# Transformer layer with top-2 experts on one core: two result rows per token, separate diagonal maxima, float16 projection

**Profile.** One profiled execution on the slowest core, in us unless ns is written; L12 is line 12 of the kernel. 1 busy time (PEld: TensorE's weight loads), 2 busy tenths in 40 slices (PEclk: granted clock), 3 DMA queues, 4 the chain that ended last, 5 costly groups with the idle time before them and its releaser, 6 DMA issues.

```text
span 1996.8 us, 46385 instructions
## 1 busy us (share of the span) xinstructions
PE 1809.7 (91%) x17118; PEld 1034.3 (52%) x17118; DVE 1589.9 (80%) x4431; ACT 993.2 (50%) x1330; POOL 818.0 (41%) x825
## 2 busy tenths in 40 slices
PE   5778889898999899989998999899999998999986
PEld 2233435454554455545453545454545677778664
DVE  7999979787988798879877987888898386655665
ACT  1467555554655465546554655465555533222311
POOL 1012144324324432344243424342434388777644
PEclk8688999999999999999999999899999999999998
DMA  4245531203021302121212121212113588999897
GB/s 137 85 161 171 189 79 30 76 2 92 18 57 44 89 22 56 46 85 27 57 46 79 34 65 36 73 39 66 39 44 111 147 119 142 141 174 135 179 269 226
DMA packets 219450, 183.99 MB, mean 92 GB/s; under 512 B 142544, under 2 KB 190168, under 8 KB 218080
## 3 DMA queue, kind: packets, MB, share of 16 engines
q1 hardware_dynamic: 192448, 144.77, 28.3%
q0 software_dynamic: 26592, 36.00, 9.7%
q10 hardware_dynamic: 192, 0.26, 0.1%
HBM read 57.82 MB, written 70.44 MB: 64 GB/s over the span
## 4 chain that ended last, share of the span: by engine, by line
PE 53%; DVE 16%; SPq 10%; DMA 6%; issue 5%; POOL 4%; ACT 4%; another core or an unknown queue 1%; POOLq 0%; ACTq 0%; DVEq 0%
PE pair L1824 15%; PE pair L1809 8%; PE pair L1787 5%; PE pair L1763 5%; DVE pair L1271 4%; PE pair L1848 3%; PE pair L1868 3%; PE pair L1737 3%; SPq L674 3%; POOL sum L958 3%; DVE max_part L1265 3%; PE pair L1895 3%; SPq L657 2%; SPq L658 2%; ACT arena L1081 2%
## 5 line engine op out<-in xcount | busy, mean ns | idle before, releaser
L1081 ACT ACTIVATE arena<-pair 128x1024 f32<-128x1024 f32 (+1 forms) x640 | 574.2, 939 | 301.3 <-PE pair L1787 275.8
L1271 DVE CUSTOM_DVE_ANT_0 pair<-pair,mask 128x512 f32<-128x512 f32 (+3 forms) x1024 | 472.5, 520 | 65.4 <-PE pair L1763 51.1
L1824 PE MATMUL pair<-feat_parts,ffn_sb 128*128 128x512 f16 x1536 | 387.9, 389 | 9.0 <-DMA feat_parts<-rows 6.8
L895 POOL TENSOR_SCALAR_AFFINE_SELECT arena<-arena 128x512 f32<-128x512 f32 x256 | 164.4, 656 | 544.4 <-ACT arena L1081 544.1
L1265 DVE TENSOR_REDUCE max_part<-pair 128x2 f32<-128x1024 f32 x256 | 312.6, 1221 | 35.0 <-PE pair L1763 21.9
L1809 PE MATMUL pair<-arena,v_sb 128*32 128x256 f32 (+1 forms) x5120 | 316.5, 372 | 5.2 <-issue 1.7
L1763 PE MATMUL pair<-arena 48*128 48x512 f16 (+3 forms) x1536 | 213.8, 344 | 65.9 <-ACT arena L1081 25.6
L958 POOL DMA_INDIRECT sum<-arena,feat x142 | 228.6, 1610 | 86.3 <-issue 37.6
L1787 PE MATMUL pair<-arena 50*128 50x256 f16 (+1 forms) x2560 | 217.6, 269 | 25.8 <-ACT arena L1081 6.7
L964 POOL TENSOR_TENSOR hidden<-silu_h,hidden 128x512 f16<-128x512 f32 x128 | 151.9, 1200 | 195.8 <-ACT hidden L1114 194.4
L1824 PEld LDWEIGHTS pair<-feat_parts,ffn_sb 128*128 128x128 f16 x1536 | 135.0, 99 | 182.8 <-issue 45.1
(11 more groups left out here) (204 smaller groups left out, 2145.6 us busy)
## 6 DMA issues: line engine op xcount, KB each, us to landing
arena<-parts SPq DMA_DIRECT2D x380, 64.0 KB, 2.3
sum<-feat_parts SPq DMA_DIRECT2D x9, 1024.0 KB, 6.5
rows<-x SPq DMA_DIRECT2D x8, 1024.0 KB, 5.5
x_sb<-x SPq DMA_DIRECT2D x16, 512.0 KB, 6.4
sum<-norm SPq DMA_DIRECT2D x14, 512.0 KB, 3.3
ffn_parts<-hidden SPq DMA_DIRECT2D x8, 768.0 KB, 4.3
arena<-ffn_parts SPq DMA_DIRECT2D x8, 768.0 KB
x_sb<-ffn_w SPq DMA_DIRECT2D x6, 768.0 KB, 5.8
```

What stands on the lines that cost most here:

```text
L895: gp.affine_select(p, p, [[0, GH], [1, P]], ALU.is_ge, 0.0, 0, -1).then_inc(masked, 1)
L1081: sc.activation(to[:, :, lo:QC], of[:, :, lo:QC], ACT.Exp, scale=SCALE / QK_SCALE ** 2).then_inc(exp_done, 1)
L1271: last = vec.tensor_tensor_reduce(scored, scored, mask[:, 512 - nk:], scale=1.0, scalar=NEG, op0=ALU.add, op1=ALU.max, accum_out=max_part[ ...
L1824: last = mm(to[:, 0:512], w_up[s][W_PART[i]][:, f, m * RH + h * P:m * RH + (h + 1) * P], feat_parts[:, A_PART[i], f, c * 512:(c + 1) * 512 ...
```

**Old kernel.**

| | before |
|---|---|
| time, median of 3 runs | 2000.88 us (1993.92 to 2008.52) |
| profiled execution: time / span | 1998.73 us / 1996.8 us |
| TensorE busy | 1809.7 us (91%) |
| VectorE busy | 1589.9 us (80%) |
| ScalarE busy | 993.2 us (50%) |
| GpSimd busy | 818.0 us (41%) |
| plain reductions of maxima, line 1265, 256 of 1221 ns | 312.6 us of VectorE |
| transposes of the attention output, line 1725 from o_tok | 18.0 us of TensorE |
| value projection, line 1749, 384 float16 matmuls | 43.6 us of TensorE |
| chain that ended last | TensorE 53%, VectorE 16%, SyncE's queue 10%, DMA 6% |

**Task.**

```python
# x: (8, 1024, 256) float32; 16 heads of 16; 8 experts, 2 for each token
h = layernorm(x) * (1 + ca) + sa
q, k, v = split(h @ w_qkv)                      # per head
p = softmax(where(causal, q @ k.T / 16, -1e30)) # 1024 x 1024 per head
x = x + ga * ((p @ v) @ w_o)
h = layernorm(x) * (1 + cb) + sb
shared = (silu(h @ w1.T) * (h @ w2.T)) @ w3.T
scores = sigmoid(h @ router_w.T)
top2 = top_k(scores + expert_bias, 2)
routed = sum over the two experts e of scores[e] * ((silu(h @ w12a[e].T) * (h @ w12b[e].T)) @ w3e[e].T)
x = x + gb * (shared + routed)
```

**Modification.**

- **Maxima.** The chunks are cut anew: seven of nine per head pair hold only scores below the diagonal and are reduced as before; two hold the eight 128 x 128 diagonal blocks. These two ScalarE copies from PSUM to one of three buffers in SBUF, GpSimd masks them there, and VectorE reduces them. The buffers come out of the ring of exponentials, which goes from eight to five.
- **Projection.** ScalarE and GpSimd split the attention output into a float16 high and low part, DMA transposes it, and TensorE does three float16 products with the split weights in place of float32.
- **Routed results.** Each token has two rows of one table, one for each choice; the indirect transfer writes its row without adding. The tables are no longer zeroed. The base is stored by itself and added when the output is made. A tile's write waits for the tile before it; before, an add waited for the tile two before.
- ORDER_OF and BANK_OF (which PSUM bank each step takes) are written anew.

```diff
-RING = 8
+RING = 5
+ARENA = 8
 MAX_CHUNKS = (
-    (((3, 0, 512, 0),), 24),
...
-    (((0, 0, 128, 0), (2, 0, 384, 128)), 3),
...
-    (((6, 512, 384, 0), (4, 512, 128, 384)), 17),
+    (((7, 0, 512, 0),), 0, 1, 512),
+    (((7, 896, 128, 0), (5, 640, 128, 128), (6, 768, 128, 256), (4, 512, 128, 384)), 1, 10, 128),
+    (((6, 0, 512, 0),), 20, 1, 512),
+    (((7, 512, 384, 0), (1, 0, 128, 384)), 2, 1, 128),
+    (((5, 0, 512, 0),), 10, 1, 512),
+    (((1, 128, 128, 0), (3, 384, 128, 128), (2, 256, 128, 256), (0, 0, 128, 384)), 9, 10, 128),
+    (((4, 0, 512, 0),), 30, 1, 512),
+    (((6, 512, 256, 0), (2, 0, 256, 256)), 22, 3, 256),
+    (((5, 512, 128, 0), (3, 0, 384, 128)), 14, 1, 128),
 )
+DIAG_AT = (1, 5)
+COPIES = 3
...
-    sum_dram = [nc.dram_tensor(f"sum{p}", [B * T + ROWS, D], F32).ap() for p in range(2)]
+    base_dram = nc.dram_tensor("base", [B * T, D], F32).ap()
+    slot_dram = nc.dram_tensor("slots", [TOPK * (B * T + ROWS), D], F32).ap()
...
+            def turn_o(f, c):                                    # SyncE
+                sp.wait_ge(o_low, f * O_SPLIT + c + 1)
...
+                for t in range(2 * c, 2 * c + 2):
+                    sp.dma_start_transpose(o_feat[:, :, :, t * P:(t + 1) * P].rearrange("p a f n -> p (a f) n"),
+                                           rows16[:, t, 0:2 * D]).then_inc(o_in[c // 2], 16)
...
             def load_sums(m):
...
-                for p in range(2):
-                    sp.dma_start((halves_a, halves_b)[p][c], sum_v[p][m // 2][:, half_rows(m), :]).then_inc(sums_in[c], 16)
+                of = own_v if m >= 2 * B - 2 else slot_v[m // 2]
+                sp.dma_start(both[c], of[:, half_rows(m), :, :]).then_inc(sums_in[c], 16)
...
-                    elif kind == "zero":
-                        sp.wait_ge(zeros_made, 1)
...
+            def select_max(b, g, p):                             # GpSimd
+                n = at_diag(b, g, p)
+                pool.wait_ge(diag_copied, n)
+                some = copy_of(n).rearrange("p (q n) -> p q n", n=P)
+                gp.affine_select(some, some, [[0, 2 * 4], [-1, P]], ALU.is_ge, NEG, 0, 1).then_inc(diag_masked, 1)
+
+            def o_rest(f, c):
+                pool.wait_ge(o_high, f * O_SPLIT + c + 1)
+                t = slice(2 * c, 2 * c + 2)
+                gp.tensor_tensor(rows16[:, t, D:2 * D], o_tok[:, t, :], rows16[:, t, 0:D], ALU.subtract).then_inc(o_low, 1)
...
             def add_tile(i):
-                pool.wait_ge(part_done, 16 * 2 * B)
-                pool.wait_ge(zeroed, ZEROED)
                 pool.wait_ge(y_ready, at_tile(i))
-                if i >= 2:
-                    sums_of(pool, i - 2)
+                if i >= 1:
+                    sums_of(pool, i - 1)
                 for t in range(RT):
-                    gp.indirect_dma_start(sum_dram[i % 2], bass.IndirectOffsetOnAxis(ap=tile_id[i % 8][:, t:t + 1], axis=0),
-                                          tile_out[i % 4][:, t, :], None, compute_op=ALU.add).then_inc(added[i % 2], 16)
+                    gp.indirect_dma_start(slot_dram, bass.IndirectOffsetOnAxis(ap=tile_id[i % 8][:, t:t + 1], axis=0),
+                                          tile_out[i % 4][:, t, :], None).then_inc(added[i % 4], 16)
...
+            def copy_max(b, v, g, p):                            # ScalarE
+                n = at_diag(b, g, p)
+                if past(n - COPIES):
+                    act.wait_ge(diag_read, n - COPIES)
+                act.wait_ge(max_full, at_max(b, g, p))
+                sc.activation(copy_of(n), buffer_of(v, ("max", g, p))[:, 0:1024], ACT.Copy).then_inc(diag_copied, 1)
...
             def maxima(b, v, g, p):                              # VectorE
-                pieces, col = MAX_CHUNKS[p % NCH]
...
-                for _, _, nk, at in pieces:
-                    for s in range(2):
-                        scored, to = of[:, s, at:at + nk], col + at // P
-                        last = vec.tensor_tensor_reduce(scored, scored, mask[:, 512 - nk:], scale=1.0, scalar=NEG, op0=ALU.add, op1=ALU.max,
-                                                        accum_out=max_part[:, s, i, to:to + 1])
-                last.then_inc(max_read, 1)
+                nk = MAX_CHUNKS[p % NCH][3]
                 dve.wait_ge(max_full, at_max(b, g, p))
+                kept(g, p, buffer_of(v, ("max", g, p))[:, 0:1024].rearrange("p (s q n) -> p s q n", s=2, n=nk)).then_inc(max_read, 1)
+
+            def diag_max(b, g, p):
+                n = at_diag(b, g, p)
+                dve.wait_ge(diag_masked, n)
+                kept(g, p, copy_of(n).rearrange("p (s q n) -> p s q n", s=2, n=P)[:, :, :, 0:P]).then_inc(diag_read, 1)
...
             def make_out(m):
...
                 vec.tensor_tensor(halves_a[c], halves_a[c], halves_b[c], ALU.add).then_inc(sum_made, 1)
+                dve.wait_ge(sum_made, 2 * m + 1)
+                vec.tensor_tensor(halves_a[c], halves_a[c], base, ALU.add).then_inc(sum_made, 1)
...
                     elif kind == "op":                           # TensorE
...
-                            for i in range(NF):
-                                last = mm(to[:, t * D:(t + 1) * D], feat[:, i, (4 * h + t) * P:(4 * h + t + 1) * P], wo_sb[:, i, :],
-                                          start=(i == 0), stop=(i == NF - 1))
+                            for x in range(len(W_PART)):
+                                for i in range(NF):
+                                    last = mm(to[:, t * D:(t + 1) * D], o_feat[:, A_PART[x], i, (4 * h + t) * P:(4 * h + t + 1) * P],
+                                              wo_sb[:, W_PART[x], i, :], start=(x == 0 and i == 0), stop=(x == len(W_PART) - 1 and i == NF - 1))
```

More of the change, by code:

```diff
@@ L126 @@
[L126 to L134, removed]
@@ L139 @@
[L139 to L146, removed]
+        max:1:0 max:1:1 max:1:2 select_max:1:1 max:1:3 max:1:4 max:1:5 share:0 share:1 diag_max:1:1 max:1:6
@@ L156 @@
[L156 to L159, removed]
@@ new lines @@
+        values:10 ln:0 values:11 raw:2 scores:14 scores:15 max:1:17 scores:16 values:12 scores:17 values:13 values:14 diag_max:1:14
+        scores:18 shifts:1 max:2:0 max_turn:1 max:2:1 select_max:2:1 max:2:2 max:2:3 values:15 values:16 values:17
+        scores:19 max:2:4 router:0 route:0 qk:3 up:0:0 up:0:1 max:2:5 select_max:2:5 values:18 values:19
+        scores:20 up:0:2 up:0:3 up:0:4 up:0:5 scores:21 scores:22 rank:0 up:1:0 up:1:1 turn_out:1 scores:23 normalise:1
+        scores:24 up:1:2 values:20 values:21 raw:3 values:22 place:0 values:23 scatter:0 hid:0 scores:25 up:1:3 up:1:4 diag_max:2:1 max:2:6 up:1:5 hid:1
@@ new lines @@
+        scores:60 scores:61 max:0:3 values:58 load_gates max:0:4 diag_max:0:1 max:0:5 max:0:6 values:59 raw:11 values:60 values:61
+        scores:62 scores:63 up:10:0 up:10:1 route:1 up:10:2 scores:64 scores:65 up:10:3 values:62 values:63
+        scores:66 up:10:4 up:10:5 max:0:7 max:0:8 hid:9 up:11:0 up:11:1 up:11:2 up:11:3 up:11:4 up:11:5 up:12:0 rank:1 place:1 select_max:0:5 hid:10
+        scores:67 scatter:4 raw:12 up:12:1 up:12:2 store:0 load_x:0 values:64 scatter:5 up:12:3 scores:68 up:12:4
@@ new lines @@
+        scores:22 down:-1:0 router:0 route:0 up:0:0 up:0:1 up:0:2 down:-1:1 up:0:3 up:0:4 up:0:5 up:1:0 up:1:1 rank:0 place:0 scatter:0 down:-1:2 load_x:1
+        up:1:2 values:19 raw:3 scores:23 max:2:4 max:2:5 select_max:2:5 diag_max:2:1 values:20 values:21 raw:4
+        scores:24 hid:0 up:1:3 up:1:4 turn_out:3 normalise:3 up:1:5 max:2:6 scores:25 scores:26 values:22 values:23 max:2:7
+        scores:27 max:2:8 diag_max:2:5 values:24 values:25 raw:5 up:2:0 scatter:1 scatter:2 turn_out:4 turn_out:5
@@ L220 @@
+        scores:73 up:11:0 up:11:1 up:11:2 up:11:3 up:11:4 up:11:5 max:0:17 diag_max:0:14 hid:10 shifts:0
+        scores:74 up:12:0 hid:11 up:12:1 turn_out:13 rank:1 place:1 scatter:4 v:1 max_turn:0 values:71 values:72 raw:14 values:73 values:74
+        scores:75 scores:76 normalise:13 turn_out:14 up:12:2 scatter:5 up:12:3 normalise:14 scores:77 up:12:4 up:12:5 up:13:0 scatter:6 hid:12 up:13:1 up:13:2
+        scores:78 scores:79 values:75 scatter:7 up:13:3 up:13:4 up:13:5 hid:13 load_gates
     """,
@@ new lines @@
+        scores:31 max:2:14 values:27 scores:32 values:28 max:2:15 scores:33 up:2:4 up:2:5 route:0 qk:3 up:3:0 up:3:1 up:3:2 up:3:3 up:3:4 turn_out:4
+        normalise:4 turn_out:5 up:3:5 up:4:0 select_max:2:14 rank:0 up:4:1 place:0 hid:2 up:4:2 up:4:3 normalise:5 up:4:4 up:4:5 hid:3 hid:4 max:2:16 max:2:17
+        diag_max:2:14 scatter:0 values:29 values:30 values:31 op:1 scores:34 raw:6 up:5:0 rest:1 up:5:1 up:5:2
+        scores:35 scores:36 var:1 values:32 values:33 values:34 values:35 shifts:2 max:3:0 max:3:1 values:36 scatter:1 select_max:3:1 up:5:3 up:5:4
@@ new lines @@
+        route:1 rank:1 place:1 scatter:4 up:8:2 up:8:3 down:3:2 raw:10 up:8:4 up:8:5 hid:8 up:9:0 up:9:1 up:9:2 up:9:3 scatter:5 turn_out:9 up:9:4
```

(73 more changed lines are left out.)

510 lines of the change are left out of this document (268 added, 242 removed).

**Outcome.** New time over old: 1.0306, so slower.

| | before | after |
|---|---|---|
| time, median of 10 runs each, on one chip | 1999.47 us (1992.34 to 2008.52) | 2061.47 us (2053.20 to 2074.39) |
| ratio, 95% interval | | 1.0306 (1.0278 to 1.0335) |
| profiled execution: time / span | 1998.73 / 1996.8 us | 2067.18 / 2065.4 us |
| TensorE, VectorE, ScalarE, GpSimd busy, us | 1809.7, 1589.9, 993.2, 818.0 | 1810.9, 1530.8, 1109.8, 921.0 |
| last value product of the attention starts at | 1574.9 us | 1559.5 us |

The last four lines come from the instructions' times in the two traces. The whole loss lies behind the last value product: this last stage grew from 421.9 to 505.9 us, by 84 us, and the batches ahead of it gave 15 us in these two traces. Two stretches of it stand out: by the starts of TensorE's first matmul of each tile, tiles 10 to 20 took 67.6 us instead of 48.4, and tiles 60 to 70 took 98.5 instead of 82.2.

A forecast was written before the change was run, and what follows sets the result against it. TensorE was taken to set the pace, its own work about unchanged; 20 to 30 us from shorter waits in the batches and perhaps 10 from cheaper transfers, less about 5 for the base, gave likeliest 1970 us, range 1905 to 2035.

The forecast's parts named there:

- TensorE sets the pace, so relief of VectorE pays little: Batches and tiles: VectorE relief pays only where TensorE idles, about 3 to 9 us in 100, more in the first 300.
- Some 230 us net off VectorE: Maxima: VectorE loses masked reductions, 472.5 + 145.3 us, and gains 128 + 192 reductions of about 1.2 us.
- TensorE's work about cancels, 38 us off against 30 to 60 on: Transposes and float16 projection save TensorE 38 us; diagonal maxima in about 768 more 128-column matmuls add 30 to 60.
- A plain transfer is cheaper to issue, 82 us of GpSimd's time, worth perhaps 10 us: Among the expert tiles: issue takes GpSimd 0.96 us instead of 1.54, 142 times; small gain since TensorE is nearly full.
- The last batches load a base as well, about 5 us back: Last batches: the base, now stored by itself, must be loaded too, taking back about 5 us.
- Each tile's writes now wait for the tile just before, so the end could grow by 57 us to about 2040 us: Expert tiles, strongest way to the other side: landings add 0.8 us to each of 71 tiles; slower by over 1%: 0.22.
- gain in the batches: Batches, including the first, where the zero stores vanish: shorter waits save 20 to 30 us.

**Why the prediction was wrong.**

**Main cause.** The change costs 62 us (ratio 1.0306) because the new way to write routed results makes the last stage, where the expert tiles run, 84 us longer (505.9 us instead of 421.9), in several parts that add up, and because little came back in the batches ahead of it. The forecast had the price of that new way wrong: it counted 5 us of gain for it (10 for cheaper transfers, less 5 for the base), and left the new wait out of its sum. Taking the parts away one after the other from the changed kernel gave these ratios to the kernel before:

| kernel | ratio | 95% interval |
|---|---|---|
| the change | 1.0306 | 1.0278 to 1.0335 |
| the same, last stage in the old order | 1.0262 | 1.0228 to 1.0296 |
| and with the wait for the tile two before, two tables | 1.0170 | 1.0141 to 1.0199 |
| and without loading and adding the base | 1.0095 | 1.0063 to 1.0127 |
| the kernel before, with plain writes for adds and nothing else | 1.0098 | 1.0063 to 1.0133 |
| the same, with a pause of about 0.75 us behind each write | 1.0040 | 1.0019 to 1.0061 |

So the wait is worth 0.9% in the old order, the separate base 0.75%, the plain writes 1.0% (uncertain by 0.35%); the new order 0.4%, which the intervals do not resolve. The differences are uncertain by about 0.45%. The wait's and that of the plain writes were each measured on one chip; those of the order and the base go across chips, each kernel against its own runs of the kernel before. What is left of the change without the order, the wait and the base is as slow as plain writes alone. If plain writes cost as much there as in the kernel before, which no run tested, the new maxima and the float16 projection bring nothing that the times resolve.

**TensorE sets the pace, so relief of VectorE pays little: right, and stronger than said.** Between 300 and 1550 us TensorE was busy 1182.25 of 1250 us before and 1174.25 after. The last value product started at 1559.9 to 1574.9 us in four traces of kernels with the old batches (mean 1566.0) and at 1555.9 to 1560.5 us in seven with the new ones (mean 1558.7): 7 us, with the first four spread over 15, where 20 to 30 were forecast.

**Some 230 us net off VectorE: wrong, but it didn't decide.** VectorE's busy time fell from 1589.9 to 1530.8 us, by 59. The masked reductions (472.5 us) and the reads of their results (145.3 us) were added up to 617.8 us, but together they ran for 489.9 us: in the trace a read starts before the operation that it belongs to has ended, and the next operation starts with the read (701.28 us for both, in one place). As time in which any instruction for maxima runs, VectorE went from 780 to 687 us; the rest of its work, which overlaps with that in part, grew by 29 us.

**TensorE's work about cancels, 38 us off against 30 to 60 on: right in the total, but by luck.** The maxima cut at 128 columns cost TensorE 6 us, by the sums of their groups (249.2 before, 255.0 after), not 30 to 60; the projection fell from 63.7 to 44.7 us and the transposes of 18 us went. That is 31 us less. But the busy time is the same (1809.7 and 1810.9 us), mainly because as many matmuls of the last stage (3109 and 3108) kept TensorE busy 393 us instead of 374, at a mean granted clock of 0.90 instead of 0.97. In the changed kernel the clock stood at the lower of its two levels, 1.2 GHz, from 1659.6 to 1680.1 us, after TensorE had started single matmuls since 1654.7: here the waiting was paid a second time in the clock.

**A plain transfer is cheaper to issue, 82 us of GpSimd's time, worth perhaps 10 us: this step failed, with the wrong sign.** GpSimd was indeed relieved (277 us busy in the last stage before, 196 after). No time came of that. With only the add replaced by a plain write the kernel took 2009.09 us against 1988.88: while transfers go out back to back, one every 1.27 us, TensorE starts single matmuls 0.7 to 1.4 us apart. With a pause behind each write, the ten tiles in which this happened took 47.2 us instead of 60.9, and 48.4 with the adds. In the changed kernel, where 16 transfers follow each other at that pace, the ten tiles of the same numbers took 67.6 us.

**The last batches load a base as well, about 5 us back: mis-sized.** Without that load and its addition the kernel took 0.75% less, 15 us, and the last eleven tiles and the close took 92.7 instead of 117.1 us. The 5 us had no working behind it. The base lies where the outputs are made and DMA and VectorE are busiest: 5.6 MB and 17 us of VectorE more in that stretch.

**Each tile's writes now wait for the tile just before, so the end could grow by 57 us to about 2040 us: the right side and a real wait, but a third of the size, and the sum had it at nothing.** It was named as the strongest way to the other side, with 0.22 for slower, and priced at 0.8 us per tile. GpSimd did wait 105.9 us for landings, 12.5 before. With the old wait put back the kernel won 18 us in the old order of steps and 7 to 14 in the new (by ratios 1.0237 to 1.0273 of three such kernels, two of which keep the new wait for the last seven tiles). In the one that has no such wait left, GpSimd waited 6.4 us for landings, but 159.4 instead of 118.6 for VectorE's next tile, and its idle time in the last stage fell by 27 us only. Put alone into the kernel before, with adds, the same wait costs 154 us. The forecast of 1970 us missed by 91, and three errors make up 80 to 90 of them: 13 to 23 us of gain in the batches that did not come, plain writes and base taken for 5 us of gain that cost about 35, and a wait and an order left out of the sum that cost about 27.

The Trainium skill, page "DMA: Bandwidth & Descriptors", section "Anatomy of one DMA — SWDGE (gpsimd) path", gives each such transfer a fixed cost of about 2.0 us, most of it completion. By the semaphore events of the changed kernel's trace a tile's writes land 2.5 us (median over 71 tiles) after the issue of the second has ended, near that, and 3.5 us after it has begun; some events are missing from the trace, so both may be low. While the outputs' loads and stores run, the chain shows 3.4 to 8.3 us from the beginning of the issue.

**What to carry to other kernels.**

When an operation on an engine off the critical path gets cheaper, ask what it will now do in the time it gains: here GpSimd sent its transfers back to back, and TensorE started its matmuls late. A wait's idle time is what it costs only where nothing else would fill it; 106 us of it were worth 7 to 18. And work moved to the close of a kernel is to be priced by what is short there, DMA and VectorE, not by TensorE's share over the whole span.

**What the runs showed of the hardware.**

- Plain indirect transfers issued by GpSimd back to back, 1.27 us apart, go with TensorE starting single matmuls 0.7 to 1.4 us apart, with no wait that the profile names: 24 matmuls that take 0.76 us in the kernel before were started over 5.8. The granted clock was 0.84 over those 21 us. With a pause of two 0.37 us clears behind each write, 408 matmuls that took 60.9 us took 47.2.
- An indirect transfer that adds took GpSimd 1.54 us to issue, a plain one 0.96 us, but the cheaper one made the slower kernel (ratio 1.0098).
- The landing of a tile's writes varies with what else DMA does: 3.5 us from the start of the second issue in the median over the tiles of the changed kernel, 3.4 to 8.3 us while the outputs are loaded and stored.
- The read of a VectorE accumulator lies mostly within the time of the operations around it: 1024 masked reductions with 472.5 us and their reads with 145.3 us ran for 489.9 us together.
